# Scan stage: sums by accumulating transpositions, side work in smaller pieces over more units, dt*u on GpSimd, differences read from PSUM

**Trace summary.** How to read it: one execution, slowest core, us unless ns; L and a number is a source line. 1 busy time by engine, 2 the same in 40 slices (tenths; PEclk the granted TensorE clock), 3 DMA queues, 4 the chain that set the end, 5 groups by cost and what they waited for, 6 DMA issues and landing times. The chain is left out here.

```text
span 2321.4 us, 35895 instructions
## 1 busy us (share of the span) xinstructions
PE 1839.8 (79%) x14362; PEld 1190.3 (51%) x14362; DVE 1312.8 (57%) x1725; ACT 1021.5 (44%) x1759; POOL 733.1 (32%) x464
## 2 busy tenths in 40 slices
PE   2798698689689688898888996788887887577766
PEld 1476367368358266676666681444443343134443
DVE  4643643554544487998989961655555551344453
ACT  5454545445445444554554532344444344022222
POOL 0155056057046155665667680122100000000000
PEclk9999699699699688998999996899889878556776
DMA  5000000000000100000000000000000000000000
GB/s 206 6 1 6 5 1 1 9 1 1 6 5 1 55 1 1 1 1 1 1 1 1 1 1 29 2 2 1 1 1 2 1 2 1 0 1 1 6 6 10
DMA packets 4846, 21.93 MB, mean 9 GB/s; under 512 B 656, under 2 KB 1808, under 8 KB 3216
## 3 DMA queue, kind: packets, MB, share of 16 engines
q1 hardware_dynamic: 4688, 19.63, 2.3%
HBM read 18.58 MB, written 1.05 MB: 8 GB/s over the span
## 5 line engine op out<-in xcount | busy, mean ns | idle before, releaser
L1468 POOL TENSOR_TENSOR mb_hc<-mb_st,mb_cr 128x1024 f32<-128x1024 f32 x128 | 315.5, 2473 | 211.3 <-DVE mb_st L1558 209.3
L1558 DVE TENSOR_TENSOR_SCAN mb_st<-mb_da,psum 128x1024 f32<-128x1024 f32 x128 | 290.2, 2278 | 44.6 <-PE psum L1247 26.6
L1271 PEld LDWEIGHTS psum<-mb_hc,pack_const 128*128 128x128 f32 x2048 | 268.0, 205 | 7.8 <-issue 4.3
L1271 PE MATMUL psum<-mb_hc,pack_const 128*128 128x128 f32 x2048 | 268.7, 288 | 0.0
L1130 POOL TENSOR_TENSOR ffn_hl<-ffn_h,ffn_hh 128x512 fp32r<-128x512 f32 x128 | 164.9, 1289 | 139.7 <-ACT ffn_hh L1034 139.4
L1247 PE MATMUL psum<-mb_dg,mb_dut 64*128 64x256 f32 x1024 | 153.6, 420 | 54.5 <-DVE mb_st L1558 51.0
L913 POOL TENSOR_TENSOR moe_hl<-moe_h,moe_hh 128x512 fp32r<-128x512 f32 x64 | 82.6, 1317 | 337.6 <-ACT moe_hh L902 337.6
L1075 DVE SCALAR_TENSOR_TENSOR ffn_h<-psum,pack_ffn,ffn_s 128x512 f32<-128x512 f32 x128 | 95.7, 750 | 156.1 <-ACT ffn_s L1044 151.2
L1384 ACT ACTIVATE mb_da<-mb_dt,decay 128x512 f32<-128x512 f32 x256 | 169.3, 711 | 0.1
L1247 PEld LDWEIGHTS psum<-mb_dg,mb_dut 64*128 64x128 f32 x1024 | 95.5, 196 | 104.8 <-issue 81.5
L1330 ACT ACTIVATE mb_cr<-psum 128x512 f32<-128x512 f32 x128 | 75.8, 592 | 147.8 <-PE psum L1256 147.4
(11 more groups left out here) (372 smaller groups left out, 3992.6 us busy)
## 6 DMA issues: line engine op xcount, KB each, us to landing
landed<-pack_experts_dram SPq DMA_DIRECT2D x8, 1024.0 KB, 8.1
pack_cross<-pack_cross_dram SPq DMA_DIRECT2D x1, 3086.0 KB, 10.2
pack_setup<-pack_setup_dram SPq DMA_DIRECT2D x1, 1313.0 KB, 6.6
Xin<-xT_dram SPq DMA_DIRECT2D x5, 256.0 KB, 2.7
pack_last<-pack_last_dram SPq DMA_DIRECT2D x1, 1088.5 KB, 5.5
out_dram<-tokens SPq DMA_DIRECT2D x4, 256.0 KB, 2.0
pack_mamba<-pack_mamba_dram SPq DMA_DIRECT2D x1, 894.0 KB, 8.9
pack_const<-pack_const_dram SPq DMA_DIRECT2D x1, 631.5 KB, 3.8
```

The costliest lines, as they stand in the source:

```text
L1271: ins = matmul(k.ps[6 + t][:, p * PAIR:(p + 1) * PAIR], w["ident"], parts[:, :, t, n, :], start=False, stop=i >= 2 * SLOTS - GN and n == G ...
L1468: nc.gpsimd.tensor_tensor(four(hC[:, u % STR, :]), four(st[:, u % STR, :]), by, ALU.mult).then_inc(read, 1)
L1558: nc.vector.tensor_tensor_scan(st[:, u % STR, :][:, way], a[:, way], x[:, way], 0.0, ALU.mult, ALU.add).then_inc(ran, 1)
```

**Starting point.**

| | before |
|---|---|
| time, median of 3 runs | 2323.57 us (2322.82 to 2327.44) |
| profiled execution: time | 2323.2 us |
| profiled execution: span | 2321.4 us |
| PE, DVE, ACT, POOL busy in the whole span | 1839.8, 1312.8, 1021.5, 733.1 us |
| the 128 scans (L1558), first to last start | 806.7 to 1383.8 us |
| between 806 and 1386 us: PE, DVE, ACT, POOL busy | 503.6, 500.4, 295.5, 376.4 us |

**Reference program.**

```python
def step(h, inp):
    dt_l, u_l, B_l, C_l = inp
    h = jnp.exp(dt_l[..., None] * A) * h + (dt_l * u_l)[..., None] * B_l[:, None, :]
    return (h, jnp.einsum('bdn,bn->bd', h, C_l))
...
x = jax.nn.silu(_causal_conv(x, conv_w, conv_b))
x_dbl = jnp.einsum('bdl,ed->bel', x, x_proj_w)
dtv = x_dbl[:, :DT_RANK]
Bm = x_dbl[:, DT_RANK:DT_RANK + D_STATE]
Cm = x_dbl[:, DT_RANK + D_STATE:]
dtv = jax.nn.softplus(jnp.einsum('brl,dr->bdl', dtv, dt_proj_w) + dt_proj_b[None, :, None])
return _selective_scan(x, dtv, -jnp.exp(A_log), Bm, Cm, Dp, z)
```

**Modification.**

`add` no longer multiplies the identity with the weighted states as moving data. The weighted states are the stationary operand of accumulating transpositions, so the sums arrive transposed (tokens on partitions); `read_sums` copies them out, `turn_back` transposes them back in two halves, and `add_skip` adds the skip term. `weigh` writes its product in an order in which a pair of sequences lies side by side. The eight rows for the rate are copied by ScalarE (`cut`), and VectorE takes B and C and their difference from PSUM (`part`). The rate with its bias is written by ScalarE (`take_rate`), and VectorE forms the bounded rate from PSUM in one instruction (`bound`). GpSimd forms dt*u and sets the marks (`drive`). The convolution is cut in halves, the slots of the side work are spread over other units, and the layer norm of a chunk moves to a later phase. On TensorE `add` stands behind the side work of its slot.

```diff
-    END = UNITS + 12
+    END = UNITS + 26
...
+            slots = {}
             if q < PH:
-                order.append(("xproj", q))
-            if ph > 0 and ph % 2 == 0:
-                order.append(("out", c - 1))
-            if q < PH:
-                order += [("rate0", q), ("rate1", q)]
-            if ph > 0 and ph % 2 == 0:
-                order.append(("center", c - 1))
-            if q < PH:
-                order.append(("bt", q))
-            if ph > 0 and ph % 2 == 0:
-                order.append(("mean", c - 1))
-            if q < PH:
-                order += [("turn0", q), ("turn1", q)]
-            if ph >= 0 and ph % 2 == 0 and c + 1 < NCH:
-                order += [(n, c + 1) for n in ("x0", "x1", "z0", "z1")]
+                slots.update({5: ("xproj", q), 7: ("rate0", q), 8: ("rate1", q), 9: ("bt", q), 12: ("turn0", q), 13: ("turn1", q)})
+            if ph >= 2 and ph % 2 == 0:
+                slots.update({4: ("back0", c - 1), 6: ("back1", c - 1), 10: ("out", c - 1)})
+            if ph >= 2 and ph % 2 == 1:
+                slots.update({3: ("center", c - 1), 6: ("mean", c - 1)})
+            if 0 <= ph < PH and ph % 2 == 0 and c + 1 < NCH:
+                slots.update({11: ("x0", c + 1), 14: ("x1", c + 1), 15: ("z0", c + 1)})
+            if 0 <= ph < PH and ph % 2 == 1 and c + 1 < NCH:
+                slots.update({0: ("z1", c + 1)})
+            order += [slots[s] for s in sorted(slots)]
...
-                parts = hC[:, u % STR, :].rearrange("p (b t n l) -> p b t n l", b=2, t=2, n=GN)
+                parts = hC[:, u % STR, :].rearrange("p (t n c) -> p t n c", t=2, n=GN)
                 for t in range(2):
                     for n in range(GN):
-                        ins = matmul(k.ps[6 + t][:, p * PAIR:(p + 1) * PAIR], w["ident"], parts[:, :, t, n, :], start=False,
-                                     stop=i >= 2 * SLOTS - GN and n == GN - 1, skip_group_check=True)
+                        ins = matmul(k.ps[6 + p // 2][:, p % 2 * 256 + t * P:p % 2 * 256 + (t + 1) * P], parts[:, t, n, :],
+                                     w["ident"], is_transpose=True, start=False, stop=i >= 2 * SLOTS - GN and n == GN - 1,
+                                     skip_group_check=True)
                 ins.then_inc(added, 1)
+
+            def turn_back(c, t):
+                pe.wait_ge(acc_read, 2 * c + 2)
+                take_side(f"back{t}", c)
+                for p in range(NPAIR):
+                    ins = nc.tensor.transpose(side[:, p * PAIR:(p + 1) * PAIR], yT[:, p, t * P:(t + 1) * P], w["ident"])
+                ins.then_inc(put, 1)
 
...
+                if q < PH:
+                    if s == 5:
+                        project(q)
+                    if s in (7, 8):
+                        rate(q, s - 7)
+                    if s == 9:
+                        turn_b(q)
+                    if s in (12, 13):
+                        turn_du(q, s - 12)
...
                 if 0 <= u - 2 < UNITS:
                     add(u - 2)
...
+            def cut(q):
+                act.wait_ge(put, use["xproj", q] + 1)
+                if q:
+                    act.wait_ge(put, use["rate1", q - 1] + 1)
+                copy(low[96:104, :], side[96:104, :]).then_inc(cutd, 1)
+
+            def take_rate(q, t):
+                act.wait_ge(bounded, 2 * q + t + 1)
+                if q:
+                    act.wait_ge(stepd, 2 * q)
+                if q % 2 == 0:
+                    act.wait_ge(zacted, q + 2)
+                nc.scalar.activation(raw[:, t, :], side, ACT.Identity, bias=w[f"dtb{q % 2}"][:, t:t + 1]).then_inc(got, 1)
+
             def copy_b(q):
...
-                four = lambda a: a.rearrange("p (b t c) -> p b t c", b=2, t=2)
-                by = cR[:, g % CR, 2 * p:2 * p + 2].rearrange("p b n l -> p b (n l)").unsqueeze(2).to_broadcast([P, 2, 2, GN * SEQ])
-                nc.gpsimd.tensor_tensor(four(hC[:, u % STR, :]), four(st[:, u % STR, :]), by, ALU.mult).then_inc(read, 1)
+                by = cR[:, g % CR, 2 * p:2 * p + 2].unsqueeze(2).to_broadcast([P, 2, 2, GN, SEQ])
+                nc.gpsimd.tensor_tensor(hC[:, u % STR, :].rearrange("p (t n b l) -> p b t n l", t=2, n=GN, b=2),
+                                        st[:, u % STR, :].rearrange("p (b t n l) -> p b t n l", b=2, t=2, n=GN), by,
...
+            def drive(q, t):
+                pool.wait_ge(stepd, 2 * q + t + 1)
+                if q:
+                    pool.wait_ge(put, use["turn1", q - 1] + 1)
+                nc.gpsimd.tensor_tensor(DU[:, t, :], DT[:, q % 2, t, :], U[:, t, :], ALU.mult).then_inc(dud, 1)
+                pool.wait_ge(dud, 2 * q + t + 1)
+                nc.gpsimd.memset(DT[:, q % 2, t, (SEQ - 1 if q % 2 else 0)::SEQ], BIG).then_inc(ready, 1)
...
-            def convolve(q, t):
+            def convolve(q, t, half):
                 d, c = q % 2, q // 2
                 cw, dst = w[f"convw{d}"], groups(conv[:, t, :])
                 tap = lambda j: pad[:, t, :, 6 - j:6 - j + SEQ] if d else pad[:, t, :, j:j + SEQ]
-                dve.wait_ge(got, use[f"x{t}", c] + 1)
-                if q:
-                    dve.wait_ge(acted, 2 * q)
-                link(ts(dst, tap(0), cw[:, t, 0:1], None, ALU.mult))
-                for j in range(1, 4):
-                    ins = stt(dst, tap(j), cw[:, t, j:j + 1], dst, ALU.mult, ALU.add)
-                    if j < 3:
-                        link(ins)
-                ins.then_inc(conved, 1)
-
-            def cut(q):
+                if half == 0:
+                    dve.wait_ge(got, use[f"x{t}", c] + 1)
+                    if q:
+                        dve.wait_ge(acted, 2 * q)
+                    link(ts(dst, tap(0), cw[:, t, 0:1], None, ALU.mult))
+                    link(stt(dst, tap(1), cw[:, t, 1:2], dst, ALU.mult, ALU.add))
+                else:
+                    link(stt(dst, tap(2), cw[:, t, 2:3], dst, ALU.mult, ALU.add))
+                    stt(dst, tap(3), cw[:, t, 3:4], dst, ALU.mult, ALU.add).then_inc(conved, 1)
+
+            def part(q):
                 dve.wait_ge(put, use["xproj", q] + 1)
                 if q:
-                    dve.wait_ge(put, use["rate1", q - 1] + 1)
                     dve.wait_ge(splitd, q)
-                nc.vector.tensor_copy(low[:, :], side[0:104, :]).then_inc(got, 1)
-
-            def split(q):
-
-                dve.wait_ge(got, use["xproj", q] + 1)
                 if q >= 2:
                     dve.wait_ge(rep, STATE * (q - 1))
-                link(nc.vector.tensor_copy(BC[:, q % 2, :], low[0:96, :]))
-                link(tt(low[0:96, :], low[0:96, :], BC[:, q % 2, :], ALU.subtract))
+                link(nc.vector.tensor_copy(BC[:, q % 2, :], side[0:96, :]))
+                dve.wait_ge(cutd, q + 1)
+                tt(low[0:96, :], side[0:96, :], BC[:, q % 2, :], ALU.subtract).then_inc(got, 1)
+
+            def split(q):
+
+                dve.wait_ge(got, use["xproj", q] + 1)
                 nc.vector.tensor_copy(BC[32:64, q % 2, :], low[32:64, :])
                 link(nc.vector.tensor_copy(mid[64:96, :], low[64:96, :]))
                 tt(BC[64:96, q % 2, :], low[64:96, :], mid[64:96, :], ALU.subtract).then_inc(splitd, 1)
 
-            def take_rate(q, t):
+            def bound(q, t):
                 dve.wait_ge(put, use[f"rate{t}", q] + 1)
-                if q:
-                    dve.wait_ge(ready, 2 * q)
-                if q % 2 == 0:
-                    dve.wait_ge(zacted, q + 2)
-                ts(raw[:, t, :], side, w[f"dtb{q % 2}"][:, t:t + 1], None, ALU.add).then_inc(got, 1)
-
-            def bound(q, t):
-                dve.wait_ge(got, use[f"rate{t}", q] + 1)
                 if q >= 2:
                     dve.wait_ge(decayed, SLOTS * (q - 1))
-                ts(DT[:, q % 2, t, :], raw[:, t, :], 40.0, None, ALU.min).then_inc(bounded, 1)
+                ts(DT[:, q % 2, t, :], side, w[f"dtb{q % 2}"][:, t:t + 1], 40.0, ALU.add, ALU.min).then_inc(bounded, 1)
 
             def step(q, t):
 
                 dve.wait_ge(softd, 2 * q + t + 1)
-                link(tt(DT[:, q % 2, t, :], raw[:, t, :], DT[:, q % 2, t, :], ALU.max))
-                if q:
-                    dve.wait_ge(put, use["turn1", q - 1] + 1)
-                link(tt(DU[:, t, :], DT[:, q % 2, t, :], U[:, t, :], ALU.mult))
-                nc.vector.memset(DT[:, q % 2, t, (SEQ - 1 if q % 2 else 0)::SEQ], BIG).then_inc(ready, 1)
+                dve.wait_ge(got, use[f"rate{t}", q] + 1)
+                tt(DT[:, q % 2, t, :], raw[:, t, :], DT[:, q % 2, t, :], ALU.max).then_inc(stepd, 1)
 
...
             def read_sums(c):
                 dve.wait_ge(added, 2 * SLOTS * (c + 1))
+                if c:
+                    dve.wait_ge(put, use["back1", c - 1] + 1)
+                for h in range(2):
+                    nc.vector.tensor_copy(yT[:, 2 * h:2 * h + 2, :].rearrange("p a n -> p (a n)"), k.ps[6 + h]).then_inc(acc_read, 1)
+
+            def add_skip(c, t):
```

(93 more changed lines are left out.)

21 lines of the change are left out of this document (11 added, 10 removed).

**After the run.** The edit saved 1.1% of the run time.

| | before | changed |
|---|---|---|
| time, median | 2323.39 us (4 runs, 2322.82 to 2327.44) | 2296.86 us (4 runs, 2292.92 to 2303.73) |
| ratio to before | | 0.9885, 95% interval 0.9858 to 0.9912 |
| span of the profiled execution | 2321.4 us | 2296.5 us |
| start of the first scan | 806.7 us | 803.9 us |
| scan stage, first scan to end of the last | 579.4 us | 547.2 us |

The kernel is 26.5 us faster, not 78. Of the 24.9 us between the two spans, the 128 scans give 32.2, the tail takes back 7.0, the part ahead of the stage gives 2.8 and the part behind it takes 3.1, though neither of those two parts was changed.

What follows compares the result with a forecast made beforehand. No single engine was taken as saturated in the scan stage; TensorE and VectorE held it up in turns. Units falling from 4.5 to 3.85 us save 83 us, the tail returns 4: 79 net, 2245 us, range 2200 to 2292.

Steps and rivals of the forecast that it cites:

- 95 us less for TensorE: Scan stage: eight transpositions (1.20 us) replace eight identity products (1.95 us) per unit, giving back some 95 of TensorE's 504 us.
- the fall of the clock: Rival: idler TensorE lowers its clock, longer chains delay its sums, phase starts stall; about 2335 us; slower given 0.08.
- VectorE's step: Scan stage: products removed and copies and minima merged or moved take VectorE from 500 to about 435 us, 3.4 per unit.
- 38 us of dt*u: Scan stage: dt*u leaves VectorE, 38 us, at 2.73 us a piece because it runs beside GpSimd.
- 14 us of the difference: Scan stage, VectorE: the difference, 2.72 us per phase (19 us), should cost about 0.7 us when read from PSUM.
- a loss of 20 us to GpSimd: Scan stage: 16 added products on GpSimd at an estimated 1.3 us each, about 20 us.
- GpSimd's total: Scan stage: GpSimd comes to about 400 us with the added products, 3.1 us for each unit.
- The tail: End of the scan stage: two copies and two turns back lengthen the serial tail by about 4 us.
- three engines land near 3.1 to 3.4 us for each unit: Scan stage, per unit: GpSimd 3.1, TensorE 3.2 and VectorE 3.4 us.
- about 3.85 us: Scan stage: engines waiting for each other in order make a unit about 3.85 us instead of 4.5, 83 us saved.

**Why the prediction was wrong.**

The forecast was 2245 us, 78 us faster; measured were 2296.86, 26.5 us faster (ratio 0.9885, 0.9858 to 0.9912). The direction was right and the size was three times too large.

**The main cause: TensorE was relieved of its longest work, and this was worth nothing.** The forecast counted 95 us less for TensorE and let it shorten every unit. With the accumulating transpositions alone put into the kernel before, the sums fell from 268.7 to 156.5 us, and the kernel took 2326.95 us, ratio 1.0006 (0.9990 to 1.0021). With the identity products put back into the changed kernel it took 2288.48 us, 8 us less than with the transpositions (the intervals of the two overlap), so the rest of the change gives the whole gain (34 us, ratio 0.9857, against its kernel before) and the transpositions none of it. Four things take their gain back. First, TensorE sets the pace only of the units without side work. These fell from 3.2 to 2.3 us; the units with side work, 4 to 12 us long, have VectorE in turn with GpSimd and round trips between engines, and are not shortened by shorter sums (with the transpositions alone, the seven phases with side work took 521.3 us instead of 525.7). Second, even the free units keep 2.3 us only for three in a row: in the last phase, with the transpositions alone, GpSimd was busy 43.4 of 44.4 us, 2.8 us for each unit, and that phase took 46.1 us instead of 49.4. Third, as TensorE idled more, its granted clock in the stage fell from 0.92 to 0.84, about 93 and 175 us at 1.2 GHz, and all its work in those stretches took twice as long, on the way from engine to engine: the feed of a unit 2.08 us and not 1.13, the products for B 3.60 us and not 1.96. Fourth, the sums now arrive transposed and have to be copied and turned back: alone, the transpositions made the stage 8.8 us shorter and its tail 7.1 us longer. With products of zeros in the side slots alone, the clock was 0.90, the products for B took 1.96 us, and the kernel took 2290.54 us, 6 us less (intervals of the two overlap), with 70 us of added products. The prediction had the fall of the clock only as its unlikely worst case. How much of the lost gain in the stage is the clock's, how much GpSimd's and how much the order's was not separated.

**VectorE's step missed as well: the blocked time moved and did not go.** The forecast took 38 us of dt*u and 14 us of the difference as gone, and 435 us as VectorE's new total; it is 479. VectorE operations with two SBUF inputs, or a copy or scaling within SBUF, wait while a GpSimd product runs: 2.73 us where 0.73 would do. This was read rightly for dt*u, but as a property of that operation. It belongs mostly to whatever comes second behind a scan. Added up, the blocked time was 106 us before and is 101 us now; it fell by 57 us on dt*u, the difference, the minimum, the gate and the layer norm's product, and rose by 52 on the convolution, a cast, the maximum and the skip terms. The halves of the convolution, spread over four units, meet GpSimd's product twice for each channel tile: with the convolution whole again the kernel took 2282.30 us, 14.6 us less. The forecast gave cutting the side work in smaller pieces no cost at all.

**What was right.** Moving dt*u to GpSimd gains: put back on VectorE, the kernel took 2308.73 us, 11.9 us more. It was sized as a loss of 20 us to GpSimd (it takes 20.9) for 38 of VectorE. The difference from PSUM takes 0.69 us. GpSimd's total is 398 us, forecast 400. What the difference, the rate and the new slots give of the 34 us was not measured one by one.

**The tail.** It was to cost 4 us and costs 7.0: the copies and turns back are there, and the products behind them run at 1.2 GHz, as the timeline of the end of the stage shows:

```profile
1362.00 3.78 PE L1283 MATMUL psum<-mb_y,pack_mamba 128*128 128x512 f32 x4 [1.98 <-DVE mb_y L1601]
...
1366.66 2.04 PE L1289 MATMUL psum<-Z,pack_const 128*128 128x512 f32 x2 [0.88 <-DVE Z L1607]
...
1369.97 2.05 PE L1294 MATMUL psum<-mb_y,pack_const 128*128 128x512 f32 x2 [1.27 <-ACT mb_y L1424]
```

The output projection and the layer norm's two products take 3.78, 2.04 and 2.05 us where they took 1.98, 1.10 and 1.10, together 3.7 us.

**The step that failed** was the one from busy time to units: "three engines land near 3.1 to 3.4 us for each unit ... I expect about 3.85 us". It let the 95 us taken off TensorE shorten every unit, where alone they changed the time by nothing (ratio 1.0006), and it had VectorE at 3.4 us (435 us), where it is 3.7 (479 us). It spread busy time evenly over units that are of two kinds, and no row led from 3.4 to 3.85. The average is 4.27 us (547.2 / 128). A small reading was off as well: VectorE was busy 57.5 us in the shorter of the two stretches that the forecast read from the kernel before, not 60 or more.

**What to carry to other kernels.**

Before time is taken off an engine, look at which units it ends, and at which engine comes next there: here it ended the short ones, GpSimd stood close behind at 2.8 us for each, and the rest of the gain was given back in the long ones, in part at half TensorE's clock. Where VectorE and GpSimd share the work, put as many SBUF operations of VectorE as can be behind one GpSimd instruction, or let them read PSUM; cutting them into more slots pays the wait once for each slot. A blocked operation that is taken away hands its wait to the next one of its kind: count what is left in that place, not only what goes.

**What the runs showed of the hardware.**

Adding work to TensorE made the kernel no slower. Four products of zeros behind the sums of 112 units, about 1.0 us in each, brought the granted clock from 0.84 to 0.93 and 2296.86 us to 2293.55; in the side slots alone they brought 0.90 and 2290.54 us (the ratios' intervals overlap with the changed kernel's in both). Products of zeros were enough to hold 2.4 GHz for more of the stage.

TensorE's idle time in the stage and the granted clock go together over all eight traces: 42 us idle and 0.95 (identity products in the changed kernel), at most 60 and 0.93 (zeros nearly everywhere; some of their records are missing), 76 and 0.92 (the kernel before), 76 and 0.90 (zeros in the side slots), 100 and 0.86 (convolution whole), 108 and 0.84 (the changed kernel), 115 and 0.83 (dt*u on VectorE), 129 and 0.82 (transpositions alone). At the same 76 us, identity products and transpositions are only 0.02 apart, so that the sums are transpositions now is hardly what lowers the clock. These are totals of stages; no run changed the kind of instruction at equal idle time.

Two executions of one kernel differ by up to 14 us (2321.66 to 2335.42 with the transpositions alone; 2292.92 to 2303.73 for the changed kernel), and the first scan, with hardly anything changed ahead of it, started between 803.9 and 817.7 us in the eight traces. Where the time of one part is wanted, the stage's own length in the trace says more than the span.
